# Graph layer on one core: x transposed before its layer norm is applied, attention biases added behind the transposes, eleven unsplit weight steps

## What was changed

x is transposed on TensorE as its halves land and copied to `x_turned`; the mean of each node is transposed too and subtracted in the turned layout. The factor rstd, a scale of each node, is applied when h, q, k and v are taken from PSUM. The q, k and v biases come as three rows in a load of their own, are transposed to columns (`att_bias`), and are added as q and k are copied behind their transposes and, for v, behind the transpose of the attention output, six pieces each; the bias matmuls at the ends of q, k and v go. The load of w_in goes from the start to behind load 13, that of src behind load 0, the rows behind load 47, three small arrays from 18 to 23, the first vectors from 16 to 18. The sum of w_in goes from before the edge count to step 15. k is transposed four steps behind its group, not two. Eleven steps are whole instead of nine (38, 47, 48, 60, 64 for 41, 46, 63), and the placement tables move by a few steps. The leading warm-up matmuls are six instead of twelve.

```diff
-WHOLE = (0, 1, 2, 3, 4, 28, 41, 46, 63)
+WHOLE = (0, 1, 2, 3, 4, 28, 38, 47, 48, 60, 64)
 SPLIT = [s not in WHOLE for s in range(len(STEPS))]
 SPLITS_BY = [sum(SPLIT[:s + 1]) for s in range(len(STEPS))]
 NTH_SPLIT = [s for s in range(len(STEPS)) if SPLIT[s]]
 
-WARM_START = 12
+WARM_START = 6
...
-STAGES = ("take scores row add_scores maximum exponent normalise "
+STAGES = ("take scores more_scores row add_scores maximum exponent normalise "
           "scale_att turn_att turned_att aggregate add_b1 elu_exp elu hidden_hi hidden_lo").split()
-HEAD_AT = dict(zip(STAGES, (1, 13, 17, 17, 16, 19, 17, 20, 22, 21, 24, 25, 26, 27, 29, 32)))
-BESIDE_AT = dict(zip(STAGES, (1, 2, 7, 7, 8, 8, 9, 10, 12, 11, 13, 14, 15, 16, 19, 21)))
-TAIL_AT = dict(zip(STAGES, (0, 1, 2, 1, 2, 3, 6, 5, 5, 5)))
+HEAD_AT = dict(zip(STAGES, (2, 13, 14, 17, 16, 16, 17, 17, 20, 23, 22, 24, 24, 26, 27, 30, 31)))
+BESIDE_AT = dict(zip(STAGES, (1, 2, 2, 7, 7, 8, 8, 9, 10, 12, 12, 13, 14, 15, 16, 19, 21)))
+TAIL_AT = dict(zip(STAGES, (0, 1, 1, 2, 1, 3, 3, 6, 5, 6, 5)))
...
-QK_TAKE, QK_TURN, QK_TURNED, V_TAKE = 0, 2, 2, 3
-PAIR_STARTS = (32, 45, 51, 57, 64, 70)
+QK_TAKE, QK_TURN, QK_TURNED, V_TAKE = (0, 0), (2, 4), (2, 4), 2
+PAIR_STARTS = (32, 45, 51, 58, 64, 69)
...
-AO_TURN, AO_HI, AO_LO = (PAIR_STARTS[-1] + k for k in (12, 12, 13))
+AO_TURN, AO_HI, AO_LO = (PAIR_STARTS[-1] + k for k in (11, 12, 13))
...
-HOT_BEFORE_LO, HOT_BEHIND_LO = 5, 3
+HOT_BEFORE_LO, HOT_BEHIND_LO = 4, 4
...
-COUNT_AT, COUNTED_AT, SCALED_AT = 4, 10, 17
+COUNT_AT, COUNTED_AT, SCALED_AT = 4, 10, 18
 L2_VECS_AFTER = 105
-ROWS_AFTER, SMALLS_AFTER, VECS_AFTER, FIRST_VECS_AFTER = 6, 18, 13, 16
-ROW_SPLIT_AT, LOW_ROWS_AT = 2, 4
+ROWS_AFTER, SMALLS_AFTER, VECS_AFTER, FIRST_VECS_AFTER = 47, 23, 12, 18
+ROW_SPLIT_AT, LOW_ROWS_AT = 60, 61
+W_IN_AFTER, SUM_AT = 13, 13
...
-        xn = hf
+        x_turned = yt
...
-            sp.dma_start(ends[:, 0, :], src).then_inc(edges_landed, 16)
...
+                if u == 0:
+                    sp.dma_start(ends[:, 0, :], src).then_inc(edges_landed, 16)
+                if u == W_IN_AFTER:
+                    sp.dma_start(w_in_sb[:, :, :], w_in).then_inc(w_in_landed, 16)
...
-            def pick_row(r):
-                nc.gpsimd.tensor_scalar(pick[:, r, :], ones[:, :], ident[:, r:r + 1], ident[:, LOW + r:LOW + r + 1],
-                                        ALU.mult, ALU.add).then_inc(pick_ready, 1)
...
-                nc.gpsimd.tensor_tensor(rstd[:, :], vpe[:, :], minus_half[:, :], ALU.pow).then_inc(rstd_ready, 1)
+                nc.gpsimd.tensor_tensor(rstd[:, n:n + 1], vpe[:, :], minus_half[:, :], ALU.pow).then_inc(rstd_ready, 1)
...
-            act.dma_start(w_in_sb[:, :, :], w_in).then_inc(w_in_landed, 16)
+            act.dma_start(dump[0:3, :], rows[0:3]).then_inc(att_bias_landed, 16)
             act.wait_ge(ident_ready, 1)
 
             nc.scalar.activation(expo[:, 0:1], ident[:, 0:1], ACT.Exp)
-            for k, (t0, t1) in enumerate(PIECES):
-                act.wait_ge(xT_psum, k + 1)
-                piece = small[:, 0:P] if k == 0 else wk[:, k - 1, 0:(t1 - t0) * P]
-                nc.scalar.copy(xT[:, t0:t1, :].rearrange("p t n -> p (t n)"), piece).then_inc(xT_f_ready, 1)
+            for a in range(2):
+                act.wait_ge(xT_psum, a + 1)
+                nc.scalar.copy(x_turned[:, a * HALF:(a + 1) * HALF], wk[:, a, 0:HALF]).then_inc(x_turned_ready, 1)
+            act.wait_ge(att_bias_psum, 1)
+            nc.scalar.copy(att_bias[:, :, :].rearrange("p t n -> p (t n)"), small[:, 0:3 * TB]).then_inc(att_bias_ready, 1)
             act.wait_ge(xT_f_ready, len(PIECES))
             nc.scalar.copy(xT_hi[:, :, :], xT[:, :, :]).then_inc(xT_hi_ready, 1)
...
-                nc.scalar.copy(halves(h[:, c % 2, :]), blocks(acc[BANK[g]])).then_inc(h_ready, 1)
+                if c < HEADS:
+                    act.wait_ge(rstd_ready, 1)
+                    nc.scalar.activation(halves(h[:, c % 2, :]), blocks(acc[BANK[g]]), ACT.Identity,
+                                         scale=rstd[:, 0:1]).then_inc(h_ready, 1)
+                else:
+                    nc.scalar.copy(halves(h[:, c % 2, :]), blocks(acc[BANK[g]])).then_inc(h_ready, 1)
...
-                    if i == LAST[g] + QK_TAKE:
+                    if i == LAST[g] + QK_TAKE[n]:
                         act.wait_ge(step_done, LAST[g] + 1)
                         if n:
                             act.wait_ge(qkT_psum, 1)
-                        nc.scalar.copy(halves(qk[:, :]), blocks(acc[BANK[g]])).then_inc(qkv_ready, 1)
-                    if i == LAST[g] + QK_TURNED:
+                        nc.scalar.activation(halves(qk[:, :]), blocks(acc[BANK[g]]), ACT.Identity,
+                                             scale=rstd[:, 0:1]).then_inc(qkv_ready, 1)
+                    if i == LAST[g] + QK_TURNED[n]:
                         act.wait_ge(qkT_psum, n + 1)
                         act.wait_ge(count_psum, 1)
-                        for a in range(2):
-                            last = nc.scalar.copy(qkT[:, 3 * a:3 * a + 3, n, :],
-                                                  wk[:, a, 0:HALF].rearrange("p (t n) -> p t n", t=3))
+                        act.wait_ge(att_bias_ready, 1)
+                        for t in range(TB):
+                            last = nc.scalar.activation(qkT[:, t, n, :], block(wk, t), ACT.Identity,
+                                                        bias=att_bias[:, t, n:n + 1], scale=1.0)
                         last.then_inc(qkT_ready, 1)
...
-                        last = nc.scalar.copy(v1[:, a * 6:a * 6 + 6, 0:MD],
-                                              acc[BANK[G_V]][:, a, 0:HALF].rearrange("p (h d) -> p h d", d=MD))
+                        last = nc.scalar.activation(v1[:, a * 6:a * 6 + 6, 0:MD],
+                                                    acc[BANK[G_V]][:, a, 0:HALF].rearrange("p (h d) -> p h d", d=MD),
+                                                    ACT.Identity, scale=rstd[:, 0:1])
...
-                    nc.scalar.copy(halves(ao_hi[:, :]), blocks(wk)).then_inc(aoT_hi_done, 1)
+                    for t in range(TB):
+                        last = nc.scalar.activation(ao_hi[:, t * P:(t + 1) * P], block(wk, t), ACT.Identity,
+                                                    bias=att_bias[:, t, 2:3], scale=1.0)
+                    last.then_inc(aoT_hi_done, 1)
...
-            spread()
-            dve.wait_ge(rstd_ready, 1)
-            for t0, t1 in PIECES:
-                cols = slice(t0 * P, t1 * P)
-                nc.vector.tensor_scalar(xn[:, cols], x_sb[:, cols], mv[:, 0:1], rstd[:, 0:1],
-                                        ALU.subtract, ALU.mult).then_inc(xn_ready, 1)
+            nc.vector.bn_aggr(mv[:, :], stats[:, :, :]).then_inc(mean_ready, 1)
+            dve.wait_ge(mean_ready, 1)
+            nc.vector.tensor_scalar(vpe[:, :], mv[:, 1:2], LN_EPS, None, ALU.add).then_inc(var_ready, 1)
+            for k, (t0, t1) in enumerate(PIECES):
+                if k == 0:
+                    dve.wait_ge(mean_psum, 1)
+                dve.wait_ge(x_turned_ready, 1 if t1 <= TB // 2 else 2)
+                nc.vector.tensor_tensor(xT[:, t0:t1, :], x_turned[:, t0 * P:t1 * P].rearrange("p (t n) -> p t n", n=P),
+                                        plane[:, 0:P].unsqueeze(1).broadcast_to([P, t1 - t0, P]),
+                                        ALU.subtract).then_inc(xT_f_ready, 1)
...
-            dve.wait_ge(w_in_landed, 16)
-            nc.vector.tensor_reduce(w_sum[:, :], w_in_sb[:, :, :].rearrange("p t c -> p c t"), AXIS.X, ALU.add).then_inc(w_sum_ready, 1)
...
+                if i == SUM_AT:
+                    dve.wait_ge(w_in_landed, 16)
+                    nc.vector.tensor_reduce(w_sum[:, :], w_in_sb[:, :, :].rearrange("p t c -> p c t"), AXIS.X,
+                                            ALU.add).then_inc(w_sum_ready, 1)
+                if i == SUM_AT + 4:
+                    dve.wait_ge(sums_psum, 1)
+                    nc.vector.tensor_copy(w_total[:, :], plane[:, 0:HID]).then_inc(w_total_ready, 1)
...
-                    nc.vector.tensor_tensor(halves(ao_lo[:, :]), blocks(wk), halves(ao_hi[:, :].bitcast(F32)),
-                                            ALU.subtract).then_inc(aoT_lo_done, 1)
+                    for t in range(TB):
+                        cols = slice(t * P, (t + 1) * P)
+                        last = nc.vector.scalar_tensor_tensor(out=ao_lo[:, cols], in0=block(wk, t), scalar=att_bias[:, t, 2:3],
+                                                              in1=ao_hi[:, cols].bitcast(F32), op0=ALU.add, op1=ALU.subtract)
+                    last.then_inc(aoT_lo_done, 1)
...
-            def turn_x(k):
-                t0, t1 = PIECES[k]
-                pe.wait_ge(xn_ready, k + 1)
-                for t in range(t0, t1):
-                    to = small[:, 0:P] if k == 0 else wk[:, k - 1, (t - t0) * P:(t - t0 + 1) * P]
```

(82 more changed lines are left out.)

## What the kernel has to compute

```python
xn = _layernorm(x, axis=-1)                      # (x - m) / sqrt(v + 1e-5)
# GNN: W1 is 768 x 6144, W2 is 6144 x 768
h = gat_layer(xn, W1, a_src1, a_dst1, b1, edge_index, concat=True)
h = jax.nn.elu(h)
gnn = gat_layer(h, W2, a_src2, a_dst2, b2, edge_index, concat=True)
# linear attention
q, k, v = split(xn @ qkv_w.T + qkv_b)
q_p = relu(q @ proj_mat.T) / sqrt(256) + 1e-3    # k_p likewise
mix = ((q_p @ (k_p.T @ v)) / (q_p @ k_p.sum())) @ proj_w.T + proj_b
x = x + gnn + mix
x = x + gelu(_layernorm(x) @ in_weight.T + in_bias) @ out_weight
```

## The kernel as it stood

| | |
|---|---|
| time, median of 3 | 182.14 us (182.04 to 182.19) |
| profiled execution | 181.65 us, span 179.9 us, granted clock 1.0 |
| PE busy | 173.9 us (97%) |
| PEld busy | 160.5 us (89%) |
| DVE busy | 159.3 us (89%) |
| ACT busy | 143.2 us (80%) |
| POOL busy | 6.9 us (4%) |
| DMA | 55.75 MB, mean 310 GB/s |

### Its profile

One profiled execution on the slowest core, in us unless ns is written; L12 is line 12 of the kernel. 1 busy time (PEld: TensorE's weight loads), 2 busy tenths in 40 slices (PEclk: granted clock), 3 DMA queues, 4 the chain that ended last, 5 costly groups with the idle time before them and its releaser, 6 DMA issues.

```text
span 179.9 us, 3056 instructions
## 1 busy us (share of the span) xinstructions
PE 173.9 (97%) x1055; PEld 160.5 (89%) x1055; DVE 159.3 (89%) x266; ACT 143.2 (80%) x252; POOL 6.9 (4%) x18
## 2 busy tenths in 40 slices
PE   7999999899999999999999999999999999999992
PEld 7769999798989987989989799999999999999760
DVE  3899996998999989999996999999999899999361
ACT  3149958987999986798988989987999999784631
POOL 7500000100000000000000000000000000000010
PEclk9999999999999999999999999999999999999999
DMA  5999999999999999989997399999999999920002
GB/s 148 326 400 402 405 368 385 402 408 397 402 406 404 342 342 380 359 297 287 409 399 308 78 347 384 318 261 390 342 284 292 342 391 409 396 97 0 0 0 87
DMA packets 20178, 55.75 MB, mean 310 GB/s; under 512 B 2778, under 2 KB 3642, under 8 KB 20164
## 3 DMA queue, kind: packets, MB, share of 16 engines
q1 hardware_dynamic: 19588, 55.02, 83.4%
q10 hardware_dynamic: 576, 0.56, 1.0%
HBM read 55.17 MB, written 0.39 MB: 309 GB/s over the span
## 4 chain that ended last, share of the span: by engine, by line
PE 78%; DMA 11%; DVE 3%; SPq 3%; ACT 2%; issue 1%; ACTq 0%
PE acc L765 59%; DMA raw<-in_w_dram 7%; PE wk L805 6%; DMA raw<-in_qkv_dram 4%; PE wk L815 4%; PE small L829 3%; SPq L286 2%; PE small L838 1%; DVE w_lo L542 1%; ACT w_hi L352 1%; PE wk L682 1%; PE small L891 1%; PE plane L797 1%; DVE hf L666 1%; PE plane L793 1%
## 5 line engine op out<-in xcount | busy, mean ns | idle before, releaser
L542 DVE TENSOR_TENSOR w_lo<-raw,w_hi 128x768 fp32r<-128x768 f32 x111 | 100.7, 951 | 4.8 <-ACT w_hi L352 4.6
L352 ACT CAST w_hi<-raw 128x768 fp32r<-128x768 f32 x111 | 90.7, 850 | 8.8 <-DMA raw<-in_qkv_dram 3.2
L765 PE MATMUL acc<-w_hi,xT_hi 128*128 128x384 f32 x114 | 32.0, 362 | 0.0
L765 PE MATMUL acc<-w_hi,xT_lo 128*128 128x384 f32 x114 | 29.2, 336 | 0.0
L765 PE MATMUL acc<-w_lo,xT_hi 128*128 128x384 f32 x114 | 29.1, 336 | 0.0
L765 PE MATMUL acc<-w_hi,hid_hi 128*128 128x384 f32 x96 | 25.7, 348 | 0.0
L765 PE MATMUL acc<-w_hi,hid_lo 128*128 128x384 f32 x96 | 24.4, 335 | 0.0
L765 PE MATMUL acc<-w_lo,hid_hi 128*128 128x384 f32 x96 | 24.4, 335 | 0.0
L765 PEld LDWEIGHTS acc<-w_hi,xT_hi 128*128 128x128 f32 x114 | 19.4, 189 | 2.3 <-issue 0.7
L765 PEld LDWEIGHTS acc<-w_hi,xT_lo 128*128 128x128 f32 x114 | 20.6, 188 | 0.0
L765 PEld LDWEIGHTS acc<-w_lo,xT_hi 128*128 128x128 f32 x114 | 20.6, 188 | 0.0
(11 more groups left out here) (122 smaller groups left out, 187.3 us busy)
## 6 DMA issues: line engine op xcount, KB each, us to landing
raw<-in_w_dram SPq DMA_DIRECT2D x96, 384.0 KB, 6.3
raw<-in_qkv_dram SPq DMA_DIRECT2D x18, 384.0 KB, 9.9
vecs<-in_vectors_dram SPq DMA_DIRECT2D x9, 768.0 KB, 6.4
raw<-in_proj_dram SPq DMA_DIRECT2D x6, 384.0 KB, 5.1
x_sb<-in_x_dram SPq DMA_DIRECT2D x1, 192.0 KB, 2.9
x_sb<-in_x_dram ACTq DMA_DIRECT2D x1, 192.0 KB, 3.2
out_dram<-yt ACTq DMA_DIRECT2D x1, 192.0 KB, 2.1
out_dram<-yt SPq DMA_DIRECT2D x1, 192.0 KB, 2.3
```

Of the source, the lines that this page charges most:

```text
L352: nc.scalar.copy(w_hi[:, n % PARTS, :], raw_of(s)).then_inc(hi_done, 1)
L542: nc.vector.tensor_tensor(w_lo[:, n % PARTS, :], raw_of(s), w_hi[:, n % PARTS, :].bitcast(F32), ALU.subtract).then_inc(lo_done, 1)
L765: last = nc.tensor.matmul(bank[:, a, 0:c1 - c0], left, right[:, c0:c1], start=opens and k == 0, stop=closes and k == len(passes) - 1)
```

## On the chip

New time over old: 1.0051, so slower.

| | before | changed |
|---|---|---|
| time, median of 9 | 182.02 us (181.43 to 182.24) | 182.66 us (182.53 to 183.11) |
| ratio | | 1.0051 [1.0037, 1.0065] |
| profiled execution | 181.65 us | 182.97 us |
| span | 179.9 us | 181.2 us |

The kernel became slower by about half a per cent, where 1% faster was forecast.

What follows compares the result with a forecast made beforehand. TensorE was taken as nearly always busy, with the gapless weight stream a close second limit until about 33 us. Gains 0.9 + 0.7 + 1.0 - 0.5 = 2.1 us, less 0.2 for DMA, gave 180.2 us, range 179.2 to 181.4.

Steps and rivals of the forecast that it cites:

- The start: First step on TensorE: transposing x beside the statistics and an earlier first weight block (7.3 to 6.5 us) gain about 0.9 us.
- The bias matmuls at the ends of q, k and v: Six matmuls in the TensorE stream, counted at half their latency each; removing them gains 1.0 us.
- The wait of 0.7 us for the copy of k: TensorE's wait before transposing k; it goes since the transpose comes two steps later, gaining 0.7 us.
- the load that landed at 32.55 us: DMA stream: this load comes only some 0.8 us earlier, TensorE wants it about 2 us earlier; 0.2 us taken off.
- Two more whole steps: On TensorE a whole step costs 1.3 us against 1.06 for a split one; two more add 0.5 us.
- the way to the other side: Small pieces delay ScalarE's roundings, or the bias load gates the first step; TensorE waits for w_lo, 182.9 us; slower 0.07.

Runs made afterwards that it cites:

- further trace: The changed kernel with the nine whole steps of the kernel before instead of eleven; measured 182.67 us, ratio 1.0054 [1.0030, 1.0078].

## Afterwards

### Why the prediction was wrong

The forecast was 180.2 us (179.2 to 181.4), 2.1 us of gain on TensorE with 0.2 taken off; measured were 182.66 us, against 182.02 before.

The main cause: the earlier start was real and was lost again by step 30, because the weight stream did not move and ScalarE's fixed order tied TensorE to it. The first step started at 6.36 us instead of 7.42, and before step 14 TensorE led by 1.7 us. At step 30 it was at 47.45 us against 47.41. Load 30 had landed at 40.44 us against 40.35: the stream ran without gaps in both kernels and carried nearly the same bytes by then, only in another order. With two of the 384 KB loads left out, step 30 of the changed kernel moved to 45.08 us, 1.7 us of its waits before that step went, and its time fell by 1.8 us; the same cut in the kernel before moved its step 30 by 0.64 us and its time by 1.1 us. How much of the lead is lost differs between executions: in a further trace, of a kernel that is the changed one up to step 31, 0.6 us of it was left at step 30 (46.83 us).

The link between stream and TensorE is not the missing weight. Step 14 starts 4 us after load 14 has landed. It is that ScalarE rounds the block of step s+6 before it takes up the work of step s+1, so that the copy of q, ready 1.7 us earlier, still started at 24.60 us (24.55 before), behind a rounding whose load came at 23.84. In that further trace the load happened to land 0.49 us earlier, and the copy of q and step 14 both came 0.48 us earlier. The Trainium skill, TensorE: Matmul & The Clock Gate, section on the architectural detail of the array, says that the queues of ScalarE and VectorE are strictly first in, first out; the trace agrees, a ready copy stood behind a rounding that waited for its load.

Point by point:

- The start was to gain 0.9 us, with the first weight block landing at 6.5. It landed at 5.24 and the start gained 1.06; then 0.3 more, since no transposes stand between steps 0 and 1. The size came out near, for another reason than the one given: the weight block was there 1.1 us before the first step, which stood right behind the transposes of the bias rows. The bias load held these up by 0.23 us; as the first piece of the turned x was ready at 6.22 us, load and transposes cost the start 0.14 us at most.
- The bias matmuls at the ends of q, k and v were put at 1.0 us for six. They were worth 0.34 us each group: from step 11 to 12 TensorE took 1.39 us before and 1.05 in the changed kernel, from step 17 to 18 it took 1.38 and 1.04. Right as work, lost with the rest of the lead.
- The wait of 0.7 us for the copy of k was to go. It went, as it also did in the kernel before when the stream was lightened, and yet 2.1 us of new waits came before step 30: 1.1 for the copy of q, 0.4 for one `w_lo`, 0.6 for the first head's turned attention. This step failed: a wait that goes back to the stream was counted as removed, where it only moves when the engine ahead of it comes sooner.
- The stream was to deliver the load that landed at 32.55 us some 0.8 us earlier, and only 0.2 us were taken off for it. That load came 0.53 us earlier (32.02), but loads 14 and 16, with w_in now ahead of them, did not move (21.86 against 21.86, 23.84 against 23.79), nor did load 28 (38.53 against 38.43). Between them loads 17 and 18 came 2.2 and 2.4 us earlier and 19 to 21 some 0.9, as the first vectors and three small arrays had been moved behind them; from load 24 on (34.61 against 34.51) that was used up. Moving small loads about inside this stream, which has no gaps, moved nothing behind the last of them. This was the decisive step, and it was mis-sized: the forecast had the load 0.8 us earlier where TensorE wants it about 2 us earlier, yet took off only 0.2 of the 1.2 between, without a reason. Of the 2.6 us that it counted as gained on TensorE (start, k, biases) nothing was left at step 30 in the trace.
- Of the last of these waits, the 0.6 us for the turned attention, a part was made by placement: its copy had been moved one step later and load 31 behind the vectors, so that the load landed at 44.08 us instead of 41.32. With both put back, steps 27 to 30 took 5.17 us instead of 5.75, and the time was 0.5 us lower, with intervals that overlap. Which of the two did it was not tried.
- Two more whole steps were put at 0.5 us. In the trace they cost 0.36 (83.42 against 83.06 us from step 30 to 84, with the nine of before put back). The time did not show it (182.67 us).
- The small pieces for the biases were named only as the way to the other side, with no term in the sum. The twelve for the attention output cost 0.9 us: they took 1.71 us instead of 0.86 on ScalarE and 1.64 instead of 0.95 on VectorE, just ahead of the last head's softmax, and TensorE waited for it at steps 89 to 91. With single copies, and the bias of v left out with the pieces, the stretch from step 84 to 92 took 10.03 us instead of 10.97, and the time fell by 0.8 us to that of the kernel before. This term was missing from the sum.

Per extra piece that is 0.17 us on ScalarE and 0.14 on VectorE, both reading PSUM. The Trainium skill, Perfetto Trace Analysis, section Optimizing Scalar/DVE Operations, gives a data-access overhead per instruction of about 51 ns for ScalarE and 125 ns for VectorE on PSUM and advises larger operations where the engine is saturated. VectorE's figure agrees with the trace. On ScalarE the pieces differ from the single copy in a second way, as each adds a column of biases, and the traces price the two apart. In the kernel before, the plain copy of the full width, and two plain copies of half the width (timeline, start us and busy us):

```profile
24.55 0.80 ACT L451 COPY qk<-acc 128x768 f32<-128x768 f32 x1
...
28.99 0.85 ACT L456 COPY scratch<-wk 128x384 f32<-128x384 f32 x2
```

The extra instruction cost 0.05 us, which agrees with the page's figure. With a column as scale the full-width copy took 0.90 us instead of 0.80 in the changed kernel, and two instructions of 128x384 took 1.08 instead of 0.90, so the column cost 0.09 to 0.10 us per instruction. An estimate from these rows for the six pieces, five extra instructions and six columns, is 0.8 us more than the single copy; measured were 0.86.

Added up in the two traces: the lead of 1.7 us gone by step 30, then 0.4 for the whole steps and 0.9 for the pieces, 1.3 us at the end. The medians differ by 0.6 to 0.9 us; the profiled execution of before was among its faster ones and that of the changed kernel among its slower ones. What made the 0.4 us wait for `w_lo` at step 27 was not tried by itself: it stayed when the stream was lightened, and in the trace VectorE waited for an exponent that ScalarE made behind the six pieces of k (1.65 us). That the pieces of k are its cause is argued, not shown. That moving the copy of q ahead of the rounding would free it was not tried either; it rests on the lighter stream and on the earlier load. The three repairs (single copies, the turned attention put back, nine whole steps) were not run together.

### What to carry to other kernels

A bottleneck engine that is busy 97% can still be paced by a stream: ask of each gain at the start whether the transfers come earlier too, and by the bytes that stand ahead of each load, not by the load that was moved. On an engine that also works ahead (rounding six steps early), a hand-over placed behind a prefetch inherits the landing time of that prefetch; look whether it can stand before the prefetch, and place all of them anew once the start moves. Moving only the taker of such a hand-over does not help by itself: with the transposes of q two steps later the kernel took 183.69 us, 0.9 more than the changed one, as TensorE then waited 1.0 us for a sum made on VectorE. When one instruction becomes six, price it on both engines that run it at the place where they stand, the operand that each piece adds included, since a softmax behind it can put the whole surplus on the critical path.

### What the runs showed of the hardware

The change halves the warm-up matmuls. In the profiled execution of the kernel with the attention output copied in one piece, TensorE stayed at its lower clock until 10.6 us: its whole-step matmuls took 847 ns, of the same shape for which the changed kernel shows 486. In the seven other profiled executions, the kernel before among them, the full clock was there by 6.9 us at the latest. The engine had run six warm-up matmuls and then sat idle for 0.23 us for x, which it did not in the profiled execution of the changed kernel. The idle time alone does not settle it: with the transposes of q moved, TensorE sat idle for 0.18 us at the same place, and its first whole-step matmuls took 486 ns. The lines of the first steps (min/median/max ns), first with the single copies and then of the changed kernel:

```profile
L779 PE MATMUL acc<-raw,xT x6: 714/847/1009, 6.8 to 10.1; 128*128 128x384 f32 x6
```

```profile
L785 PE MATMUL acc<-raw,xT x11: 486/486/590, 6.4 to 9.7; 128*128 128x384 f32 x11
```

The duration is what shows the lower of the two levels (1.2 against 2.4 GHz); the granted-clock column prints 1.00 in this stretch as well, so it cannot be read as proof of full speed in the first microseconds. Together with a first step that began 0.40 us later, it put step 2 back by 2.25 us, and step 30 by 0.36. Whether the shorter warm-up causes it was not tried; the kernel before, with twelve, had the full clock later (6.9 us) than the changed one did in its own profiled execution (6.0).
